# Q's four return transfers issued directly behind K's, ahead of the unit's loads and stores

**Profile.** One profiled execution on the slowest core, in us unless ns is written; L12 is line 12 of the kernel. 1 busy time (PEld: TensorE's weight loads), 2 busy tenths in 40 slices (PEclk: granted clock), 3 DMA queues, 4 the chain that ended last, 5 costly groups with the idle time before them and its releaser, 6 DMA issues. The chain is left out here.

```text
span 3811.9 us, 83734 instructions
## 1 busy us (share of the span) xinstructions
PE 3667.9 (96%) x20132; PEld 3175.4 (83%) x20133; DVE 2245.5 (59%) x7065; ACT 2254.6 (59%) x9436; POOL 1102.9 (29%) x1054
## 2 busy tenths in 40 slices
PE   7999999999999988999999999999987999999999
PEld 5888888888888866788888888888876999999998
DVE  5555555555555545788888888888884333333333
ACT  6777777777777766667777677677761222222222
POOL 2222222222222211323323333333223333333333
PEclk9999999999999999999999999999998999999999
DMA  6566565656566555555555555555554545555443
GB/s 211 187 193 195 184 192 189 198 185 195 182 200 191 188 179 186 176 169 170 181 171 175 178 173 172 176 176 176 176 186 127 131 87 119 122 119 114 83 73 54
DMA packets 600210, 623.15 MB, mean 163 GB/s; under 512 B 88399, under 2 KB 395599, under 8 KB 600016
## 3 DMA queue, kind: packets, MB, share of 16 engines
q1 hardware_dynamic: 546368, 554.95, 46.3%
q0 software_dynamic: 34336, 67.28, 9.6%
q10 hardware_dynamic: 19440, 0.15, 0.3%
HBM read 336.99 MB, written 288.76 MB: 164 GB/s over the span
## 5 line engine op out<-in xcount | busy, mean ns | idle before, releaser
L1112 POOL TENSOR_TENSOR p_sb<-p_sb,rden 128x512 f32<-128x512 f32 x256 | 267.0, 1043 | 2015.9 <-DVE rden L1051 2015.9
L834 ACT ACTIVATE p_sb<-ps_s,sbias,sscale 128x128 f32<-128x128 f32 x1024 | 455.6, 455 | 180.1 <-DVE sbias L1025 180.1
L862 ACT ACTIVATE pT<-ps_pt 128x512 f32<-128x512 f32 x256 | 153.1, 598 | 451.3 <-PE ps_pt L753 451.3
L660 PE MATMUL ps_q<-slots,xT_h 128*128 128x512 f32 x1024 | 411.6, 402 | 0.4 <-DVE xT_l L914 0.4
L660 PE MATMUL ps_y<-slots 128*128 128x512 f32 x1024 | 399.0, 390 | 9.5 <-DVE slots L1030 9.5
L661 PE MATMUL ps_q<-slots,xT_h 128*128 128x512 f32 x1024 | 400.0, 391 | 0.0
L662 PE MATMUL ps_q<-slots,xT_l 128*128 128x512 f32 x1024 | 399.9, 391 | 0.0
L662 PE MATMUL ps_y<-slots 128*128 128x512 f32 x1024 | 399.5, 390 | 0.0
L661 PE MATMUL ps_y<-slots 128*128 128x512 f32 x1024 | 398.4, 389 | 0.0
L1221 POOL DMA_INDIRECT out<-yw,meta x135 | 213.1, 1578 | 477.8 <-DVE yw L1282 431.3
L921 DVE SCALAR_TENSOR_TENSOR ln_room<-x_rows,w_raw 128x512 f32<-128x512 f32 x512 | 339.2, 690 | 2.4
(11 more groups left out here) (170 smaller groups left out, 9716.9 us busy)
## 6 DMA issues: line engine op xcount, KB each, us to landing
k_moved<-k_blocks SPq DMA_DIRECT2D x256, 256.0 KB, 2.1
q_moved<-q_blocks SPq DMA_DIRECT2D x256, 256.0 KB, 2.1
kT<-k_moved SPq DMA_DIRECT2D x1024, 64.0 KB, 2.0
q_parts<-q_moved SPq DMA_DIRECT2D x1024, 64.0 KB, 2.6
slots<-w_parts SPq DMA_DIRECT2D x64, 352.0 KB
ln_room<-in_x SPq DMA_DIRECT2D x64, 256.0 KB, 2.9
c_in<-in_ctxT SPq DMA_DIRECT2D x128, 128.0 KB, 3.5
xT_parts<-xT_h SPq DMA_DIRECT2D x64, 256.0 KB, 2.5
```

Of the source, the lines that this page charges most:

```text
L660: pe.matmul(out_, a_h, b_h, start=start and i == 0, stop=False)
L834: ins = nc.scalar.activation(p_sb[:, c], ps_s[:, c], ACT.Exp, bias=sbias[:, h:h + 1], scale=sscale[:, n % 2, h:h + 1], accum_out=den[:, h: ...
L1112: nc.gpsimd.tensor_tensor(heads4(p_sb[:, :]), heads4(p_sb[:, :]), over_heads(rden[:, :]), ALU.mult).then_inc(p_scaled, 1)
```

**Old kernel.**

- time, median of 3 runs: 3814.88 us
- profiled execution, its own time: 3813.6 us
- its span: 3811.9 us
- mean granted TensorE clock: 0.988
- TensorE matmuls busy: 3667.9 us (96%)
- ScalarE busy: 2254.6 us (59%)
- VectorE busy: 2245.5 us (59%)
- GpSimd busy: 1102.9 us (29%)
- packets of the sync engine's queue, share of 16 DMA engines: 46.3%

**Task.**

```python
x = x + xattn(layernorm(x), ctx)      # below
x = x + moe(layernorm(x))             # top 2 of 8 experts, silu(gate) * up

def xattn(h, c):
    q = rmsnorm((h @ Wq).reshape(B, Sq, H, D), gq)
    k = rmsnorm((c @ Wk).reshape(B, Skv, H, D), gk)
    v = (c @ Wv).reshape(B, Skv, H, D)
    scores = einsum('bqhd,bkhd->bhqk', q, k) / sqrt(D)
    return (einsum('bhqk,bkhd->bqhd', softmax(scores), v)).reshape(B, Sq, H * D) @ Wo
```

**Patch.** In a unit the sync engine now issues the four transfers that bring back Q directly behind the four that bring back K, and then the loads and stores; before, the loads and stores stood between. No transfer, wait or buffer is added or taken away.

```diff
@@ -595,6 +595,7 @@
                         if there(u, 1):
                             send(Quad(it, n - 1), q_blocks, q_turned, q_moved, q_sent)
                             fetch(Quad(it, n - 1), k_moved, k_sent, kT, k_here)
+                            fetch(Quad(it, n - 1), q_moved, q_sent, q_parts, q_here)
                         if isinstance(u, int) and u == 1:
                             load_pieces(range(QUADS * UP_TO_Q, len(pieces)))
                             if first_pass:
@@ -621,8 +622,6 @@
                                 store_n(seq(it, here - 3))
                         elif seq(it, here - 2).there:
                             store(seq(it, here - 2))
-                        if there(u, 1):
-                            fetch(Quad(it, n - 1), q_moved, q_sent, q_parts, q_here)
                         if there(u):
                             send(Quad(it, n), k_blocks, k_turned, k_moved, k_sent)
                         if n == 3 and there(u):
```

**After the run.** The edit saved 1.3% of the run time.

The changed kernel takes 3764.61 us (median of 4 runs, 3763.04 to 3765.74) against 3813.52 us before, measured beside it. The ratio is 0.9874, with a 95% interval of 0.9854 to 0.9893: 48.9 us or 1.3% faster. One run of before, 19154.24 us, took five times as long as the other three; it is left out of the ratio, and without it the median of before is 3812.15 us, 47.5 us above the changed kernel. The profiled execution of the changed kernel took 3765.74 us, its span is 3764.0 us, and its mean granted TensorE clock 0.989 (0.988 before), and in the middle of both passes it is 1.00 before and after, so the clock is not the reason.

A forecast was written before the change was run, and what follows sets the result against it. The prediction took TensorE to set the pace in the attention passes, with its 57.9 us wait before the score products as the most to gain. It counted on 32 us: 3814.9 - 32 = 3783 us, range 3752 to 3820 us.

The forecast's parts named there:

- TensorE sets the pace, and its wait for Q is what can be given back: In both attention passes, TensorE sets the pace and stands still before the score products 43 times, 57.9 us in all.
- Q's return moves forward by about 2.8 us in an even unit: In an even unit Q's return started at 2010.93 us, K's transfers were issued by 2007.85 us: about 2.8 us earlier.
- The stalls lie behind even units: A TensorE stall lasts 1.35 us, less than the 2.8 us by which Q's return moves in an even unit.
- The most that can come back is 57.9 us: TensorE's whole wait before the score products, 57.9 us or 1.5% of the time, is the upper limit of the gain.
- A little over half of the 57.9 us comes back, 32 us, as part will reappear at another wait: Of TensorE's stalls before the score products, 32 us return; those behind odd units stay in part, some time reappears elsewhere.
- The prediction's other figure: If nearly all TensorE stalls before the score products lie behind even units, 50 us come back.
- The sync engine finds Q's store done, so the new place costs little: Q's store, issued at 2005.59 us, lands by 2007.7 us, in time for the end of issuing K's four transfers.
- The way to a slower kernel: K's store lands later, delaying Q's return in odd units: TensorE waits 0.5 us in each of 128, 64 lost, 3847 us.

**Why the prediction was right, and where it was short.**

The attention goes through 128 units in each of two passes, two units for a sample, an even and an odd one; Q's return, the four transfers that bring the transposed Q back from HBM, stood behind five loads and stores in an even unit and behind one store in an odd one. The main cause of the 48.9 us: in the even units of the second pass, Q's return came too late, TensorE stood before the score products, and with the return issued ahead of the five loads and stores these stalls are gone. The number that shows it: TensorE's wait for the repacked Q in the second pass fell from 39.1 us in 38 units to 5.3 us in 3, and measured between the starts of its matmuls 46.0 us came out at that place in 60 units. The first pass, with the same transfers moved but almost no stalls, stayed the same within 1 us.

- *TensorE sets the pace, and its wait for Q is what can be given back.* Right. It was 96% busy before and is 97% now, and the gain lies at that wait.
- *Q's return moves forward by about 2.8 us in an even unit.* Right for the issue: on average of the second pass from 5.3 to 2.4 us after Q's store, 2.9 us. The prediction left out that its pieces would also land sooner (a median of 3.6 us behind the loads, 2.0 us ahead of them; the last of the four landed 5.7 and then 3.4 us after the first was issued), which brought Q a further 2.3 us forward.
- *The stalls lie behind even units.* Right, and more sharply than it was put: once the second pass runs, all 37 stalls (34.1 us) waited for a Q of an even unit. The prediction read the whole kernel's wait and did not ask for it by pass, so it named neither the pass nor the reason: there Q is back 1.5 us later against TensorE than in the first pass, 1.0 us because its return takes 5.7 instead of 4.7 us to land, and 0.6 us because it is turned and stored later. The latter most likely comes from VectorE, busy 81% there and 51% in the first pass; why the landing takes longer is open.
- *The most that can come back is 57.9 us.* This bound held, but it was not the right one. The 57.9 us contain three waits of 23.2 us in all at the starts of the two passes, which the change did not shorten (25.0 us after). On the other side, a stall costs more than the idle time in its row. Over nearly the whole second pass the row lost 34.1 - 2.3 = 31.8 us, and the span there lost 44.5 us. Matmuls overlap, and a stall makes them stop overlapping: it counts as idle only after the last one's end, and the first product behind it takes longer. In the 60 odd units the 46.0 us from start to start are 34.1 us of idle time, 5.0 us from the start of the score products to the next group (the first of the eight took 353 ns on average before and 275 ns after), and 6.9 us that the overlap with the group before hides from the idle time. The Trainium skill's page "Perfetto Trace Analysis", section "Tensor Engine Instruction (MATMUL, LD_WEIGHTS)", says that the profiler estimates a TensorE instruction's end rather than observing it. No run here can show where the true end lies; the gap between 31.8 us of idle time and 44.5 us of span fits with it, and starts are the safer measure.
- *A little over half of the 57.9 us comes back, 32 us, as part will reappear at another wait.* This is the step that was mis-sized: 48.9 us came back. The share of a half had no row behind it. Of the steady stalls nearly all went (34.1 us to 2.3 us), and what reappeared was 3.0 us, in the even units. The visible idle time fell by 30.6 us at this wait, near the 32 us that were named, but that is luck: it is all of the steady part, and not half of the whole, and the span fell by half as much again. The prediction's other figure, 50 us if nearly all stalls lie behind even units, came near the time for a wrong reason too, since it counted the starts of the passes in and the longer products out. The measured 3764.6 us lies 18 us below the predicted 3783 us and inside the range of 3752 to 3820 us.
- *The sync engine finds Q's store done, so the new place costs little.* Right in the second pass, where Q's store lands after 2.0 us in even units and the sync engine waits for it for 2.4 us in 1200 us. Wrong in the first pass: there it takes 3.4 us in even units, as it did before the change (3.5 us), which the median of 2.1 us over all units hides. Over the whole kernel the sync engine waits 45.2 us in 45 units, 41.8 us of it before the second pass. In the middle of the first pass TensorE shows no wait for Q behind it.
- *The way to a slower kernel: K's store lands later behind the loads, and Q's return starts later in odd units.* It happened, but small. K's store of the even units lands after 6.4 us instead of 4.7 us in the second pass, and Q's return in the odd units starts 1.2 us later. Most of that went into slack that the prediction did not count: before, Q of an odd unit lay ready for 2.9 us on average until ScalarE used it, now 1.0 us. Where the slack ran out, TensorE stalled twice, 2.3 us in all, and measured from start to start the place before the score products took 2.8 us more in 60 units. The prediction priced this at 0.5 us in each of 128 units, 64 us; it was about 0.05 us a unit.

Open: how much of the gain is the earlier issue and how much the shorter landing. By the traces each alone (2.9 us of issue, 2.3 us of landing, against waits of ScalarE of up to 2.9 us) would have removed nearly all of the stalls; no kernel that separates them was run.

**What to carry to other kernels.**

When one engine issues all DMAs in program order, put first the transfer whose consumer has the least slack, even if it must wait a moment for its source; prefetches used a unit later can stand behind it. Ask for a wait by stage before pricing it: the same order was harmless in one pass and cost 45 us in the other, because there Q came back 1.5 us later against TensorE. And price a TensorE stall from start to start of its groups, since the idle row understates it (31.8 us of idle time stood for 44.5 us of span here).

**What the traces showed that was not expected.**

- A return of 64 KB pieces issued right behind five loads and stores took 3.3 to 3.6 us to land (medians of the two passes), and 2.0 us when issued ahead of them, with the same data and the same queue; in turn K's store of the same unit, which had Q's return between the loads and itself before and stands right behind the loads now, went from 4.7 to 6.4 us in the second pass and from 2.9 to 3.8 us in the first. The delay moves to whoever stands last.
- ScalarE's wait of up to about 1 us for Q's return was free: in the first pass it waited 12.6 us in 24 units, up to 1.1 us, and TensorE 0.4 us. In the odd units of the second pass the repacked Q was ready 0.87 us before the score products started on average in the changed kernel, 0.20 us before the change, and 0.05 us in those that stalled.
- ScalarE's wait for Q in the second pass (69.7 us from 1500 to 2700 us, 4.9 us after) for the most part did not vanish but moved: in the same stretch its wait for the softmax bias grew from 84.9 to 153.1 us, and no wait of TensorE grew by it. On an engine off the limit a wait can nearly double at no cost.
